# Loads packed, V projected with k, and the split of the row maxima moved to GpSimd ahead of their turn

**Profiler page.** How to read it: one execution, slowest core, us unless ns; L and a number is a source line. 1 busy time by engine, 2 the same in 40 slices (tenths; PEclk the granted TensorE clock), 3 DMA queues, 4 the chain that set the end, 5 groups by cost and what they waited for, 6 DMA issues and landing times.

```text
span 252.4 us, 5601 instructions; the slowest of 8 cores (248.0 to 252.4 us)
## 1 busy us (share of the span) xinstructions
PE 217.8 (86%) x1648; PEld 149.2 (59%) x1648; DVE 162.3 (64%) x323; ACT 106.4 (42%) x210; POOL 74.5 (30%) x64
## 2 busy tenths in 40 slices
PE   0499825999899999899979998999699999999990
PEld 0465101243444354544769976887477888999990
DVE  0058649688799986120454595698836636799855
ACT  0161131567475666688431442454122233554410
POOL 0402284073552000000000050985403432453302
PEclk9998555599999999999997999999979999999996
DMA  5573998223300000230000012053400000220002
GB/s 92 161 121 94 217 191 282 67 65 78 112 4 2 3 5 1 62 130 4 4 0 3 0 38 89 1 139 113 125 1 0 3 1 0 65 62 3 0 1 83
DMA packets 11387, 15.29 MB, mean 61 GB/s; under 512 B 3253, under 2 KB 8373, under 8 KB 11360
## 3 DMA queue, kind: packets, MB, share of 16 engines
q1 hardware_dynamic: 8416, 9.16, 13.9%
q0 software_dynamic: 1872, 5.33, 8.6%
q10 hardware_dynamic: 1072, 0.44, 0.7%
HBM read 13.79 MB, written 0.52 MB: 57 GB/s over the span
## 4 chain that ended last, share of the span: by engine, by line
PE 65%; DMA 10%; issue 8%; DVE 8%; SPq 4%; ACT 2%; POOL 1%; DVEq 0%; POOLq 0%; ACTq 0%
PE ring L623 18%; PE scored L623 16%; PE pv L553 9%; PE scored L531 6%; PE ring L504 5%; DMA stage<-in_guT 3%; DMA wk<-in_Wk 3%; DMA qs<-mrow 3%; SPq L428 2%; DVE mrow L863 1%; PE misc L592 1%; PE pv L652 1%; PE misc L652 1%; SPq L437 1%; DMA qs<-qp 1%
## 5 line engine op out<-in xcount | busy, mean ns | idle before, releaser
L623 PE MATMUL scored<-xr,wg 128*128 128x512 f32 (+1 forms) x270 | 57.0, 364 | 0.5 <-issue 0.5
L850 DVE TENSOR_REDUCE mx<-ring 128x1 f32<-128x512 f32 (+1 forms) x80 | 51.9, 680 | 6.8 <-PE ring L508 3.9
L721 ACT ACTIVATE pr<-scored 128x512 f32<-128x512 f32 x72 | 40.5, 598 | 25.9 <-PE scored L531 14.8
L623 PEld LDWEIGHTS scored<-xr,wg 128*128 128x128 f32 x270 | 45.3, 198 | 7.3 <-issue 1.0
L504 PE MATMUL ring<-ks,qs 104*128 104x512 bf16 (+1 forms) x96 | 34.8, 396 | 9.4 <-DVE mx L850 8.2
L623 PE MATMUL ring<-wd,hr 128*128 128x256 f32 x288 | 39.7, 295 | 0.0
L1098 POOL TENSOR_TENSOR wg<-stage,wg 128x768 fp32r<-128x768 f32 x16 | 29.1, 1829 | 34.6 <-ACT wg L784 34.6
L623 PEld LDWEIGHTS ring<-wd,hr 128*128 128x128 f32 x288 | 37.5, 191 | 0.5
L1003 DVE SCALAR_TENSOR_TENSOR ga<-th,scored 128x512 f32<-128x512 f32 (+1 forms) x30 | 17.3, 575 | 21.5 <-ACT th L770 21.4
L553 PE MATMUL pv<-pr,vs 128*32 128x128 f32 x576 | 28.4, 288 | 0.4 <-ACT pr L721 0.3
L776 ACT CAST hr<-hf 128x512 fp32r<-128x512 f32 x24 | 14.9, 621 | 32.7 <-DVE hf L1017 25.4
(11 more groups left out here) (159 smaller groups left out, 239.5 us busy)
## 6 DMA issues: line engine op xcount, KB each, us to landing
stage<-in_guT POOLq DMA_DIRECT2D x8, 384.0 KB, 6.1
stage<-in_guT SPq DMA_DIRECT2D x8, 384.0 KB, 3.8
stage<-in_dT SPq DMA_DIRECT2D x5, 384.0 KB, 3.2
qs<-qp SPq DMA_DIRECT2D x24, 64.0 KB, 2.6
stage<-in_dT POOLq DMA_DIRECT2D x3, 384.0 KB, 3.4
xt<-in_xT SPq DMA_DIRECT2D x4, 256.0 KB, 7.1
sel<-in_sel POOLq DMA_DIRECT2D x1, 576.0 KB, 12.0
x_own<-in_xo SPq DMA_DIRECT2D x1, 512.0 KB, 10.9
```

What stands on the lines that cost most here:

```text
L623: last = nc.tensor.matmul(dst, lhs(a, c), rhs(b, c), start=(first and i == 0), stop=(stop and i == len(pairs) - 1))
L721: nc.scalar.activation(pr[x % NPR][:], scored[x % RB][:], ACT.Exp, scale=SCALE).then_inc(exp_done, 1)
L850: nc.vector.tensor_reduce(dst, bank[:, 0:len(unit) * keys].rearrange("p (n k) -> p n k", k=keys), AX.X, ALU.max).then_inc(ring_free, 1)
```

**Timings so far.**

| | us |
|---|---|
| time, median of 3 (lowest to highest) | 254.03 (253.71 to 254.31) |
| the profiled execution's own time | 255.1 |
| its span on the slowest core, core 3 | 252.4 |
| spans of all cores | 248.0 to 252.4 |
| TensorE busy | 217.8 (86%) |
| VectorE busy | 162.3 (64%) |
| ScalarE busy | 106.4 (42%) |
| GpSimd busy | 74.5 (30%) |
| attention, from the first maxima unit to the last values | about 21.5 to 121.9 |

**Reference program.**

```python
def reference(x, Wq, Wk, Wv, Wo, gate_weight, gate_up_proj, down_proj, similarity):
    # x: (4, 1024, 256) f32; 16 heads of 16, one shared k and v head
    q = (x @ Wq).reshape(B, T, 16, 16).transpose(0, 2, 1, 3)
    k, v = x @ Wk, x @ Wv
    s = jnp.einsum('bhqd,bkd->bhqk', q, k) * 16 ** -0.5
    s = jnp.where(causal, -jnp.inf, s)
    o = jnp.einsum('bhqk,bkd->bhqd', softmax(s), v)
    x = layernorm(x + merge_heads(o) @ Wo)
    p = softmax(x @ gate_weight.T)                  # 32 experts
    w, idx = top_k(p, 8)                            # the last 4 may be moved to a similar one of the first 4
    combine = one_hot(reroute(idx, similarity)) weighted by w / sum(w)
    for e in range(32):                             # 96 hidden columns each
        g, u = split(x @ gate_up_proj[e].T)
        y += (silu(g) * u) @ down_proj[e].T * combine[:, e]
    return layernorm(x + y)
```

**Modification.** The input x and the three projection matrices each come in one or two transfers with long rows, where there were four and three. V is no longer projected by itself: its 16 columns stand behind the six copies of k's, so that its transposed rows come out of the k projection; ScalarE copies them to SBUF and TensorE turns them, eight matmuls with an identity. The masks come as one packed tensor together with a negated identity. The maxima are split into three parts by four GpSimd instructions while they are still columns, and one matmul with the negated identity turns all 24; VectorE copies the result, and one transfer writes the three rows. The plan knows when the first staged weights and the q rows arrive, sets a turn four units after the last unit of its chain instead of two, and lets GpSimd's low cuts yield by 2 us. The transfers of `x_own` and `wo` are issued behind the first chain's rows.

```diff
+QKV = D + 16 * 6 + HD
...
-            due.append((n, 2))
+            due.append((n, 4))
...
-    load, fetch = 3.4, 7.0
+    load, fetch = 3.4, 6.0
+    arrive = {("cut", k, "ACT"): 8.0 + 2.0 * k for k in range(NSTAGE)}
+    arrive.update({("ring", r): {(0, 1): 3.0, (1, 0): 7.0, (1, 1): 11.0}.get((CHAINS[n][0] // 2, CHAINS[n][1]), 0.0)
+                   for r, (kind, n, _) in enumerate(RING) if kind == "unit"})
...
-        needs = [("max", r - RB)] * (r >= RB) + [("max", LAST_UNIT[n])] * (kind == "turn")
+        needs = [("max", r - RB)] * (r >= RB) + [("split", n)] * (kind == "turn")
...
     for n in range(len(CHAINS)):
-        before = ("max", turn[n])
-        for k, engine in enumerate(("ACT", "DVE", "ACT", "DVE")):
-            add("split", ("split", n, k), engine, 0.2, before)
-            before = ("split", n, k)
+        add("split", ("split", n), "POOL", 1.6, ("max", LAST_UNIT[n]))
...
-        add("score", ("score", x), "PE", cost, *([("split", n, PARTS)] if x == first[n] else []), *[("exp", x - RB)] * (x >= RB))
+        add("score", ("score", x), "PE", cost, *([("max", turn[n])] if x == first[n] else []), *[("exp", x - RB)] * (x >= RB))
...
-    yields = {"cut": 0.5, "gate": 0.9, "tanh": 0.2, "multiply": 0.6}
+    yields = {"low": 2.0, "cut": 0.5, "gate": 0.9, "tanh": 0.2, "multiply": 0.6}
...
-                    late = {"split": load if name[0] == "score" else 0.0, "cut": fetch if name[0] == "cut" and name[2] == "ACT" else 0.0}
+                    late = {"max": load if name[0] == "score" else 0.0, "cut": fetch if name[0] == "cut" and name[2] == "ACT" else 0.0}
                     seen = [done[need] + wake[engine] + late.get(need[0], 0.0) for need in needs]
-                    begin = max([now[engine]] + seen)
+                    begin = max([now[engine], arrive.get(name, 0.0)] + seen)
...
-            maskM = sbe("maskM", [P, P], BF16)
-            maskT1, maskT2 = sbe("maskT1", [P, STRIPS, HALF], BF16), sbe("maskT2", [P, HH, HALF], BF16)
-            mrow = sbe("mrow", [HH, len(CHAINS), PARTS, P], BF16)
-            mneg, mrest = sbe("mneg", [HH, len(CHAINS), P]), sbe("mrest", [HH, len(CHAINS), P])
+            signs = sbe("signs", [P, 3 * P], BF16)
+            negative, maskM = signs[:, 0:P], signs[:, P:2 * P]
+            maskT1 = signs[:, 2 * P:2 * P + HALF].unsqueeze(1).to_broadcast([P, STRIPS, HALF])
+            maskT2 = signs[:, 2 * P + HALF:3 * P].unsqueeze(1).to_broadcast([P, HH, HALF])
+            mrow = sbe("mrow", [PARTS * HH, len(CHAINS), P], BF16)
+            mparts, mrest = sbe("mparts", [P, len(CHAINS), PARTS, HH], BF16), sbe("mrest", [P, len(CHAINS), HH])
+            vT = sbe("vT", [SROWS + HD, T])
...
-                xt = sbf("xt", [P, KC, T])
-                wq, wk6, wv = sbf("wq", [P, KC, D]), sbf("wk6", [P, KC, SROWS]), sbf("wv", [P, KC, HD])
+                xt = sbf("xt", [P, SPANS, KC, KSPAN])
+                wqkv = sbf("wqkv", [P, KC, QKV])
...
+        kv_ps = [bank[0:SROWS + HD, 0:KSPAN] for bank in (scored[2], ring[2])]
...
                 for i in range(SPANS):
-                    for c in range(KC):
-                        cols = slice(i * KSPAN, (i + 1) * KSPAN)
-                        sp.dma_start(xt[:, c, cols], xT[:, c, cols]).then_inc(x_loaded[i], 16)
+                    sp.dma_start(xt[:, i], xT[:, i]).then_inc(x_loaded[i], 16)
...
+
+                def maxima_rows(n):
+
+                    j, a = CHAINS[n]
+                    sp.wait_ge(ring_free, turned(n) + 1)
+                    sp.dma_start(qs[XROWS:MROWS, a * HH:(a + 1) * HH, slot(j)], mrow[:, n, :]).then_inc(m_loaded[n], 16)
+
+                maxima_rows(0)
                 sp.dma_start(x_own[:], xo.rearrange("(j p) d -> p j d", p=P)).then_inc(late_loaded, 16)
                 sp.dma_start(wo[:], Wo.rearrange("(c p) n -> p c n", p=P)).then_inc(late_loaded, 16)
-
-                def maxima_rows(n):
-
-                    j, a = CHAINS[n]
-                    sp.wait_ge(mrow_ready, n + 1)
-                    for c in range(PARTS):
-                        sp.dma_start(qs[XROWS + c:XROWS + c + 1, a * HH:(a + 1) * HH, slot(j)],
-                                     mrow[:, n, c, :]).then_inc(m_loaded[n], 16)
-
-                maxima_rows(0)
                 sp.dma_start(gate[:], gateT.rearrange("(c p) n -> p c n", p=P)).then_inc(late_loaded, 16)
...
             def _(pe):
                 def project(i):
-                    pe.wait_ge(x_loaded[i], 16 * KC)
+                    pe.wait_ge(x_loaded[i], 16)
                     for a in range(HA):
                         dst = q_ps[i][a].rearrange("p (j t) -> p j t", t=P)
                         for c in range(KC):
-                            own = xt[:, c, i * KSPAN:(i + 1) * KSPAN].rearrange("p (j t) -> p j t", t=2 * P)[:, :, HALF:HALF + P]
-                            last = nc.tensor.matmul(dst, wq[:, c, a * P:(a + 1) * P], own, start=(c == 0), stop=(c == KC - 1))
+                            own = xt[:, i, c].rearrange("p (j t) -> p j t", t=2 * P)[:, :, HALF:HALF + P]
+                            last = nc.tensor.matmul(dst, wqkv[:, c, a * P:(a + 1) * P], own, start=(c == 0), stop=(c == KC - 1))
                         last.then_inc(q_done, 1)
                     for c in range(KC):
-                        last = nc.tensor.matmul(k_ps[i], wk6[:, c, :], xt[:, c, i * KSPAN:(i + 1) * KSPAN],
-                                                start=(c == 0), stop=(c == KC - 1))
+                        last = nc.tensor.matmul(kv_ps[i], wqkv[:, c, D:QKV], xt[:, i, c], start=(c == 0), stop=(c == KC - 1))
                     last.then_inc(k_done, 1)
-                def project_v():
-                    pe.wait_ge(wv_loaded, 16)
+                def turn_v():
+                    pe.wait_ge(ident_loaded, 16)
+                    pe.wait_ge(vT_ready, SPANS)
                     pe.wait_ge(q_rest, HA)
+                    rows = slice(SROWS, SROWS + HD)
                     for kb in range(KB):
-                        for c in range(KC):
-                            last = nc.tensor.matmul(v_ps[:, kb * HD:(kb + 1) * HD], xt[:, c, kb * P:(kb + 1) * P], wv[:, c, :],
-                                                    start=(c == 0), stop=(c == KC - 1))
+                        last = nc.tensor.matmul(v_ps[:, kb * HD:(kb + 1) * HD], vT[rows, kb * P:(kb + 1) * P], ident[rows, rows],
+                                                start=True, stop=True)
                     last.then_inc(v_done, 1)
...
                     if r >= RB:
                         pe.wait_ge(ring_free, r - RB + 1)
                     if kind == "turn":
-                        if n in COMBINED:
-                            pe.wait_ge(mx_ready, COMBINED.index(n) + 1)
-                        else:
-                            pe.wait_ge(ring_free, LAST_UNIT[n] + 1)
-                        pe.wait_ge(ident_loaded, 16)
-                        nc.tensor.transpose(bank[0:HH, 0:P], mx[:, n], ident[:]).then_inc(ring_ready, 1)
+                        pe.wait_ge(m_split, 4 * (n + 1))
+                        parts = mparts[:, n].rearrange("p c h -> p (c h)")
+                        nc.tensor.matmul(bank[0:PARTS * HH, 0:P], parts, negative, start=True, stop=True).then_inc(ring_ready, 1)
...
-                        pe.wait_ge(masks_loaded, 64)
+                        pe.wait_ge(masks_loaded, 32)
...
-                        pe.wait_ge(m_loaded[n], 16 * PARTS)
+                        pe.wait_ge(m_loaded[n], 16)
...
-                project_v()
+                turn_v()
...
             def _(act):
-                nc.scalar.dma_start(wq[:], Wq.rearrange("(c p) n -> p c n", p=P)).then_inc(wqk_loaded, 16)
-                nc.scalar.dma_start(wk6[:], Wk6.rearrange("(c p) n -> p c n", p=P)).then_inc(wqk_loaded, 16)
+                nc.scalar.dma_start(wqkv[:], Wqkv).then_inc(wqkv_loaded, 16)
                 nc.scalar.dma_start(kab[:], kab_d).then_inc(kab_loaded, 16)
-                nc.scalar.dma_start(wv[:], Wv.rearrange("(c p) n -> p c n", p=P)).then_inc(wv_loaded, 16)
                 nc.scalar.dma_start(ident[:], ident_d).then_inc(ident_loaded, 16)
...
                     nc.scalar.copy(kh[:, cols], k_ps[i]).then_inc(kh_ready, 1)
                     act.wait_ge(krest_ready, i + 1)
                     nc.scalar.copy(km[:, cols], krest[:, cols]).then_inc(km_ready, 1)
+                    nc.scalar.copy(vT[SROWS:SROWS + HD, cols], kv_ps[i][SROWS:SROWS + HD]).then_inc(vT_ready, 1)
                 def exps(x):
                     act.wait_ge(st_ready, x + 1)
                     if x >= NPR:
                         act.wait_ge(pv_done, x - NPR + 1)
                     nc.scalar.activation(pr[x % NPR][:], scored[x % RB][:], ACT.Exp, scale=SCALE).then_inc(exp_done, 1)
-
-                def split(n, k):
-
-                    if k == 0:
-                        act.wait_ge(ring_free, turned(n) + 1)
```

(100 more changed lines are left out.)

**Forecast.** At the start of attention no engine is full and the order of the queues bounds the kernel. The terms -8.4 + 2 - 1.8 make about -8.2 us on 254.03: 245.8 us, range 241.5 to 251.5.

**After the run.** The kernel now needs 3.0% less time.

The kernel after takes 246.4 us (245.6 to 247.1 in three runs), where the kernel before took 254.0. The ratio is 0.970 with a 95% interval of 0.965 to 0.975, so 7.6 us are gained. The profiled execution took 246.39 us, with a span of 244.4 us on its slowest core, core 7; the spans of the cores lie between 239.2 and 244.4 us.

A forecast was written before the change was run, and what follows sets the result against it.

The forecast's parts named there:

- Its main reading: Start of attention: no engine is full, the order of the queues bounds the kernel.
- the rival: GpSimd's queue: a weight cut ahead of the first split keeps the stall, V delays maxima 2 us: 256 us; slower 0.09.
- What held the first chain up: Before the first split: ScalarE sits in a weight cut waiting for its transfer until 33.61 us; rows sent only at 38.31.
- First scores at about 35.4 us: Start of attention: first scores at about 35.4 us, not 43.84, some 8.4 us earlier.
- the start: Projections to first maxima: packed loads about 1 us earlier, V waiting for ScalarE's last copies; together called zero.
- the turn with its copy: Between the first split and the rows' transfer: turn and copy take 1 us.
- One transfer, about 4 us: Maxima rows to first scores: one transfer takes about 4 us, where three took 5.5 from first issue to score.
- Split 2.6 us: GpSimd, ahead of the turn: four tiny instructions at 0.56 us each, with their waits, take about 2.6 us.
- Given back 2 us for maxima done ahead: Before the first scores: about three maxima units of 0.68 us that the old order had done ahead, 2 us lost.
- 1.5 to 2 us from later waits: Later in attention: fewer waits for maxima rows, with VectorE relieved, bring 1.5 to 2 us.
- What follows attention is unchanged: After attention: work is shifted and otherwise unchanged.

**Why the prediction was right, and where its steps were not.**

The prediction gave 245.8 us in a range of 241.5 to 251.5, faster; measured were 246.4. Its main reading held: at the start of attention no compute engine was full, and the order of in-order queues set the pace. It passed over the 16 DMA engines: in the window from 30 to 40 us on which it rests their busy share is 1.09, at 244 GB/s, and rows that were sent off early were late there, as the runs below show. The main cause of the gain is that TensorE's idle time in attention fell from 12.0 to 2.6 us (mean of the eight cores), while its first maxima unit came 3.4 us later; the work itself takes 88 us either way, so attention ended 6.2 us earlier. Two parts of the change make it together. With the new plan's constants alone, the kernel before went from 254.0 to 250.6 us; with all of the change but the plan's constants it took 253.0 and 254.2, no gain to speak of. So the rest of the change, the split on GpSimd with it, saved time only with the new plan, which puts the split ahead of the weight cuts and the turn further behind its chain. With the old constants the rival came about that the prediction had named at 256 us: GpSimd had two weight cuts ahead of the first split, and TensorE waited 5.59 us for it.

Step by step:

- **What held the first chain up.** The prediction named one wait: ScalarE sat in a weight cut until its transfer came at 33.61 us, with the split behind it. That wait was there, but it was not alone. With the first three cuts moved behind that split and nothing else changed, the kernel took 255.1 us (ratio 1.004, 0.9998 to 1.008). On one core the split was then through by 31.6 us, and TensorE waited 7.42 us for the rows of the maxima, which SyncE could send only after issuing `wo` until 34.17; the second chain's split stood behind the fourth cut, and VectorE waited 7.13 us there. The change took these waits away together. On the order within a queue, the Trainium skill, page "DMA: Bandwidth & Descriptors", section "Queues, rings and completion order", says that a DMA engine consumes the descriptors of one ring in order; the trace agrees so far: of what stood ahead of these rows on SyncE's queue, the last of the transfers that write q into `qs` landed at 40.29 us and the two big loads, `x_own` and `wo`, at 39.90 and 41.52, these rows' own packets, issued at 34.27, moved from 39.82 to 42.17, and the scores began at 43.34.
- **First scores at about 35.4 us.** They came at 39.05, 4.8 us earlier than before instead of 8.4. The step that failed is the start, which I had called zero: loads about 1 us earlier against V's later end. Packed loads let the projections start at 8.5 us instead of 8.9 on the mean of the cores; over all the kernels profiled it was 8.7 with them and 8.9 without. V's turn waited 4.04 us for ScalarE and took 3.56, so that on the slowest cores the first maxima unit moved from 21.51 to 26.02, and by 3.4 us on the mean. The 4.5 us here, the split (1.4 less than forecast) and the turn with its copy (0.4 more) make 3.5 of the 3.65 us that the first scores missed.
- **One transfer, about 4 us.** From its issue at 34.92 us to the scores it was 4.1, but that is luck: the rows' packets had moved by 36.53, and TensorE was not idle before these scores. Eight maxima units stood between the turn and the scores in its queue. Where the rows went out early, as with V projected by itself, the step was too small: issued at 30.9 us on the mean of the cores, they were used at 36.7, 5.8 us later.
- **Split 2.6 us.** It took 1.2: from 32.31 to 33.52, in four steps of 0.2 us with pauses of about 0.15. The row I had sized it by, a `pow` of 0.56 us, was three times too long.
- **Given back 2 us for maxima done ahead.** About a third of it: 21 maxima units were issued before the first scores in the kernel before, 20 after, on every core, so one unit of about 0.7 us was given back and not three. The scores came later than forecast, and nearly as many maxima were done by then. This makes good 1.3 of the 3.65 us above.
- **1.5 to 2 us from later waits.** From the first scores to the first gate matmul the slowest core went from 79.46 to 77.89 us, 1.6 less with the unit given back in it; TensorE's idle time there fell from 3.5 to 1.8 us on the mean. The relief of VectorE, which the prediction gave as the reason, does not bring this alone: with the turn only two units behind its chain the idle time was 3.9 us, and the split was on GpSimd there too.
- **What follows attention is unchanged.** On the slowest cores it got 1.6 us shorter as well (129.1 to 127.5 us), 1.0 on the mean. TensorE was granted more clock there, after a stretch in which it had been busy for 7.65 of 10 us in both kernels. The windows of the slowest core before, and then of the slowest after (us, then busy us of PE, PEld, DVE, ACT and POOL, then the granted clock, DMA share and GB/s):

```profile
175.00:185.00 10.00, 7.65 (x32) 5.86 (x31) 6.54 (x10) 3.08 (x5) 4.62 (x3) 0.92 0.27 79
185.00:195.00 10.00, 10.00 (x42) 7.50 (x41) 5.85 (x9) 2.26 (x5) 2.58 (x2) 0.91 0.00 0
```

```profile
169.00:179.00 10.00, 7.65 (x36) 5.82 (x35) 7.45 (x11) 2.39 (x4) 3.59 (x2) 1.00 0.29 80
179.00:189.00 10.00, 10.00 (x51) 7.99 (x50) 5.76 (x10) 3.36 (x6) 3.88 (x3) 1.00 0.00 0
```

  The clock is 0.92 and 0.91 before and 1.00 after. With V projected by itself that part took 128.6 us on the mean again, though nothing in it differs. Over all the kernels profiled, with and without parts of the change, the mean lies between 126.9 and 128.6 us, and from core to core of the kernel after between 125.7 and 128.1. I count this term as not caused by the change, but it isn't settled.

On the slowest cores the three terms are 4.8 us to the first scores, 1.6 to the end of attention and 1.6 behind it, which is the difference of the spans, 252.4 less 244.4. The prediction had 8.4, then 0.2 the other way (2 given back less 1.8), then nothing. So the first term missed by 3.6 us, and the second made good half of that and the third the other half. That the sum came within 1 us is luck: inside attention the gain was 6.4 us on these cores and 6.2 on the mean, not 8.2, and no run ties the rest to the change.

The delay of V costs little, since something else would be late without it. With V projected by itself the first maxima came 2.7 us earlier and the kernel took 247.4 us, no less than the 246.4 of the change. Rows issued at 29.80 us on one core were waited for until 37.87, and TensorE's mean idle time ahead of the first scores rose from 0.8 to 2.6 us. Attention ended 1.2 us earlier, and the part behind it was 1.3 us longer.

Of the plan's constants, the distance of the turn is worth 3.3 us (249.7 us with two units instead of four) and the arrival times 2.4 (248.8 without them, the mean of two runs). The place of the first rows ahead of the two big loads is worth about 1.6 (248.0 with it undone), in the kernel after; in the kernel before with the new plan it made no difference clear of the noise (250.6 and 250.4).

Open: from that last kernel, the one before with the new plan and its rows ahead of the loads (250.4 us), to 246.4 the change differs by the split on GpSimd, VectorE's relief, the single transfer, V and the packed loads. V and the loads can be no large part by the numbers above; the other three were not tried apart, nor was the yield of the low cuts. So about 4 of the 7.6 us are shown to come from these parts together, and not which of them. Nor were the first chain's rows tried on a queue without the transfers of q ahead of them.

**What to carry to other kernels.**

Where engines work through fixed queues, look for every late transfer that an item ahead of the critical one waits for, on all queues at once: taking away one such wait gained nothing here, because two others ended within a few us of it. A step moved to an idle engine gains only if the order of that engine's queue is made with it. And before a delay at the head is mended, see what the next step would then wait for: of 2.7 us of earlier maxima, 1.8 went into waiting for a transfer behind others on its queue.

**What the runs showed of the hardware.**

A transfer of a few KB can take long behind larger ones on its queue while staged weights arrive. With V projected by itself, the 24 rows of one chain, 6 KB, were issued at 29.80 us on one core and used only at 37.87; the 16 DMA engines had a share of 1.02 and moved 256 GB/s there between 30 and 40 us. Ahead of them on SyncE's queue were 24 transfers of 64 KB with q's rows, the last of which landed at 37.77. The rows' packets began to move 4.2 us after their issue, at 34.01, and were through at 36.91. In the kernel after, where they were issued later (33.6 us on the mean of the cores instead of 30.9), they began 1.5 us after it on seven cores and 1.9 on the eighth. It is not that all of q's rows must be through first: on another core of the kernel with V by itself the rows began 1.5 us after their issue as well, and q's rows moved for 2.5 us more.

In the kernel before, two bf16 subtracts of 8 x 128 in the same line took very different times. The timeline of its slowest core:

```profile
36.28 1.81 POOL L1098 TENSOR_TENSOR wg<-stage,wg 128x768 fp32r<-128x768 f32 x1
36.43 1.81 DVE L863 TENSOR_TENSOR mrow<-mrest,mrow 8x128 bf16<-8x128 f32 x1
...
45.40 0.28 DVE L863 TENSOR_TENSOR mrow<-mrest,mrow 8x128 bf16<-8x128 f32 x1 [0.23 <-ACT mrow L730]
```

The VectorE instruction that overlaps GpSimd's low cut took 1.81 us and ended 0.15 us after it; the same one without a low cut beside it took 0.28. The Trainium skill, page "SBUF — State Buffer", section "Who interferes with whom", says that a VectorE instruction with two SBUF inputs contends with a GpSimd instruction that reads SBUF, as the two share a read interface; the trace agrees, 1.81 against 0.28 us. The split on GpSimd takes these subtracts off VectorE.

In the kernel after, TensorE's granted clock was at 0.50 (1.2 GHz) when it had waited 4.04 us for V's rows, and at 1.00 from 16 to 20 us, as the wait began: the 16 passes of V's turn took 3.56 us on the slowest core, where the 32 passes of the old projection in the kernel before took 3.64 at a clock of 1.00 (2.4 GHz).
